# Edge counts stored as a low and a high bf16 part, and turned in bf16

### What is the reference?

```python
def sage_conv(h, W_l, b_l, W_r):
    aggr = segment_sum(h[src], dst, n) * inv_deg      # mean over incoming edges
    return aggr @ W_l + b_l + h @ W_r
for e in range(4):                                    # experts
    h = x
    for l in range(2):                                # layers
        h = relu(sage_conv(h, Wl[e, l], bl[e, l], Wr[e, l]))
out = sum over the top 2 experts of a node, weighted by softmax gates
x = layernorm(x + out)
x = layernorm(x + message_layer(x, edge_attr, src, dst))
```

### What does the change do?

The stored row of counts becomes two bf16 rows of the same total size: the low part, count - 256 * high, and the high part, round(count / 256). ScalarE scales the turned block by 1/256 and adds 12582912, which rounds to an integer; VectorE subtracts that number again (high part) and then computes the low part from PSUM, in three pieces. The copy on ScalarE alone is replaced by this. `turn_counts` becomes an fp32 transpose. In a slot, `turn_row` turns the low part in bf16, and adds the high part times 256 where the largest degree is over 128; a second flag tells this to TensorE.

```diff
@@ -42,6 +42,8 @@
 SLOTS = RANKS * TR
 RING = NT // 2
 EXACT = 2048.0
+
+WIDE, BASE16, MAGIC = 128.0, 256.0, 12582912.0
 ZV = 6
 
 
@@ -96,7 +98,7 @@
         INV = first.enter_context(nc.sbuf_tensor("INV", [P, NP], F32))
         AG1 = first.enter_context(nc.sbuf_tensor("AG1", [P, NP], F32))
     INVB = INV[:, :].bitcast(BF16)
-    AROW = sb("AROW", [P, NP], F32R)
+    AROW = sb("AROW", [P, 2, NP], BF16)
     ATS = sb("ATS", [P, NT, P], F32R)
     BB = sb("BB", [P, 2, D])
     BIASED1 = AG1[:, 0:2 * D].rearrange("p (a d) -> p a d", a=2)
@@ -127,13 +129,16 @@
     zero16 = sb("zero16", [P, P], BF16)
     before16 = sb("before16", [P, P], BF16)
     ident = sb("ident", [P, P])
-    identr = sb("identr", [P, P], F32R)
+    ident16, ident256 = sb("ident16", [P, P], BF16), sb("ident256", [P, P], BF16)
     maxdeg = sb("maxdeg", [P, 1])
-    large = sb("large", [P, 1], I32)
+    large = sb("large", [P, 2], I32)
     cnt = AGX[0:1, 1:3, :].rearrange("p t d -> p (t d)")[:, 0:NT * ET].rearrange("p (w k) -> p w k", w=NT)
     scratch_row = AG1[0:1, :]
     degf = AG1[:, :]
-    ROWS = X[:, 0:5, :].rearrange("p t d -> p (t d)").rearrange("p (a n) -> p a n", a=2)
+
+    SHIFTED = X[:, 0:5, :].rearrange("p t d -> p (t d)").rearrange("p (a n) -> p a n", a=2)
+    ROWS = X[:, 5:10, :].rearrange("p t d -> p (t d)").bitcast(BF16).rearrange("p (a h n) -> p a h n", a=2, h=2)
+    magic = sb("magic", [P, 1])
     blocks = sb("blocks", [1, 2, NT], I32)
 
     CH = sb("CH", [P, RANKS, NE, NT])
@@ -175,6 +180,7 @@
     gate_ps, gate_sub, gate_exp = sem("gate_ps"), sem("gate_sub"), sem("gate_exp")
     high_ready, low_ready, large_ready = sem("high_ready"), sem("low_ready"), sem("large_ready")
     agg_ps, agg_read = sem("agg_ps"), sem("agg_read")
+    shifted_ready, shifted_read, high_part = sem("shifted_ready"), sem("shifted_read"), sem("high_part")
     rows_ps, rows_ready, rows_stored = sem("rows_ps"), sem("rows_ready"), [sem(f"rows_stored{i}") for i in range(2)]
     chosen_ready, places_ps, entries_ready = sem("chosen_ready"), sem("places_ps"), sem("entries_ready")
     list_made, list_cleared, listed, list_loaded = sem("list_made"), sem("list_cleared"), sem("listed"), sem("list_loaded")
@@ -244,7 +250,7 @@
         weights(1, 0)
         for w in range(NT):
             sp.wait_ge(rows_ready, w + 1)
-            sp.dma_start(dram["counts"][w * P:(w + 1) * P, :], ROWS[:, w % 2, :]).then_inc(rows_stored[w % 2], 16)
+            sp.dma_start(dram["counts"][w * P:(w + 1) * P, :], ROWS[:, w % 2, :, :].rearrange("p h n -> p (h n)")).then_inc(rows_stored[w % 2], 16)
         sp.wait_ge(agg_ps, len(SPANS) * KT)
         for e in range(2, NE):
             weights(e, 0)
@@ -317,7 +323,7 @@
         pool.wait_ge(list_loaded, 16)
         for stored in rows_stored:
             pool.wait_ge(stored, 16 * (NT // 2))
-        fetch(AROW[:, :], dram["counts"].bitcast(F32R), 0, 0, arow_loaded)
+        fetch(AROW[:, :, :].rearrange("p h n -> p (h n)"), dram["counts"], 0, 0, arow_loaded)
         pool.wait_ge(h1_stored, 16 * NE * NT)
         for j in range(2):
             fetch(OWN[:, j, :], dram["hidden"], j, 1, own_loaded[j])
@@ -325,7 +331,7 @@
         for j in range(SLOTS):
             if j + 1 < SLOTS:
                 pool.wait_ge(turned_ps, j + 1)
-                fetch(AROW[:, :], dram["counts"].bitcast(F32R), j + 1, 0, arow_loaded)
+                fetch(AROW[:, :, :].rearrange("p h n -> p (h n)"), dram["counts"], j + 1, 0, arow_loaded)
             if 0 < j < SLOTS - 1:
                 pool.wait_ge(own_ps, j)
                 fetch(OWN[:, (j + 1) % 2, :], dram["hidden"], j + 1, 1, own_loaded[(j + 1) % 2])
@@ -371,10 +377,10 @@
 
             act.wait_ge(rows_ps, w + 1)
             if w > 1:
-                act.wait_ge(rows_stored[w % 2], 16 * (w // 2))
+                act.wait_ge(shifted_read, w - 1)
             for b, (t0, nt) in enumerate(SPANS):
-                last = nc.scalar.copy(ROWS[:, w % 2, t0 * P:(t0 + nt) * P], ps[:, b, 0:nt * P])
-            last.then_inc(rows_ready, 1)
+                last = nc.scalar.activation(SHIFTED[:, w % 2, t0 * P:(t0 + nt) * P], ps[:, b, 0:nt * P], ACT.Identity, bias=magic[:, :], scale=1.0 / BASE16)
+            last.then_inc(shifted_ready, 1)
 
         act.wait_ge(low_ready, 1)
         for w in range(KT):
@@ -473,7 +479,9 @@
         nc.vector.tensor_tensor(ind, ge[:, 0:NT, :], ge[:, 1:NT + 1, :], ALU.subtract).then_inc(ind_ready, 1)
         dve.wait_ge(iota_i, 1)
         dve.wait_ge(consts, 1)
-        nc.vector.tensor_copy(identr[:, :], ident[:, :])
+        nc.vector.tensor_copy(ident16[:, :], ident[:, :])
+        nc.vector.tensor_scalar(ident256[:, :], ident[:, :], BASE16, None, ALU.mult)
+        nc.vector.memset(magic[:, :], MAGIC)
         step(nc.vector.tensor_copy(iota16, iota32))
 
         dve.wait_ge(counts_ps, 1)
@@ -649,18 +657,36 @@
         step(nc.vector.tensor_copy(keep["present"][:, :, :], cnt))
         dve.wait_ge(degrees_read, NT)
         step(nc.vector.tensor_reduce(maxdeg[:, :], degf, AX.X, ALU.max))
-        nc.vector.tensor_scalar(large[:, :], maxdeg[:, :], EXACT, None, ALU.is_gt).then_inc(large_ready, 1)
+        nc.vector.tensor_scalar(large[:, 0:1], maxdeg[:, :], EXACT, None, ALU.is_gt)
+        nc.vector.tensor_scalar(large[:, 1:2], maxdeg[:, :], WIDE, None, ALU.is_gt).then_inc(large_ready, 1)
         step(nc.vector.tensor_scalar(INV[:, :], degf, 1.0, None, ALU.max))
         step(nc.vector.reciprocal(INV[:, :], INV[:, :]))
         step(nc.vector.tensor_scalar(degf, degf, 1.0, None, ALU.min))
         step(nc.vector.tensor_tensor(INV[:, :], INV[:, :], degf, ALU.mult))
 
         logits()
+
+        def parts(w):
+
+
+            dve.wait_ge(shifted_ready, w + 1)
+            if w > 1:
+                dve.wait_ge(rows_stored[w % 2], 16 * (w // 2))
+            nc.vector.tensor_scalar(ROWS[:, w % 2, 1, :], SHIFTED[:, w % 2, :], MAGIC, None, ALU.subtract).then_inc(high_part, 1)
+            dve.wait_ge(high_part, w + 1)
+            dve.sem_inc(shifted_read, 1)
+            for b, (t0, nt) in enumerate(SPANS):
+                here = slice(t0 * P, (t0 + nt) * P)
+                last = nc.vector.scalar_tensor_tensor(ROWS[:, w % 2, 0, here], ROWS[:, w % 2, 1, here], -BASE16, ps[:, b, 0:nt * P], ALU.mult, ALU.add)
+            last.then_inc(rows_ready, 1)
+
         n = 0
         for t0, nt in SPANS:
             for k in range(KT):
                 dve.wait_ge(agg_ps, n + 1)
                 nc.vector.tensor_tensor(AGX[:, k, t0 * P:(t0 + nt) * P], ps[:, 4 + n % 4, 0:nt * P], INV[:, t0 * P:(t0 + nt) * P], ALU.mult).then_inc(agg_read, 1)
+                if n < NT:
+                    parts(n)
                 n += 1
             if t0 == 0:
                 gates()
@@ -828,6 +854,7 @@
 
         pe.wait_ge(large_ready, 1)
         beyond = pe.value_load(large[0:1, 0:1], min_val=0, max_val=1)
+        wide = pe.value_load(large[0:1, 1:2], min_val=0, max_val=1)
 
         def sum_rows(k, bank, t0, nt, counts, dt):
 
@@ -851,17 +878,11 @@
         def turn_counts(w):
 
 
-            def blocks_of(counts, one):
-                for s in range(NT):
-                    mm = nc.tensor.matmul(ps[:, s // 4, s % 4 * P:(s % 4 + 1) * P], counts[:, s, w * P:(w + 1) * P], one, start=True, stop=True)
-                mm.then_inc(rows_ps, 1)
-
             if w > 0:
                 pe.wait_ge(rows_ready, w)
-            with pe.If(beyond < 1):
-                blocks_of(ATR, identr[:, :])
-            with pe.If(beyond > 0):
-                blocks_of(AT, ident[:, :])
+            for t in range(NT):
+                mm = nc.tensor.transpose(ps[:, t // 4, t % 4 * P:(t % 4 + 1) * P], AT[:, t, w * P:(w + 1) * P], ident[:, :])
+            mm.then_inc(rows_ps, 1)
 
         pe.wait_ge(low_ready, 1)
         n = 0
@@ -902,17 +923,19 @@
         def turn_row(j):
 
 
-            def blocks_of(counts, one):
+            def blocks_of(parts):
                 for s in range(NT):
-                    mm = nc.tensor.matmul(ps[:, 5 + s // 4, s % 4 * P:(s % 4 + 1) * P], counts[:, s * P:(s + 1) * P], one, start=True, stop=True)
+                    bank = ps[:, 5 + s // 4, s % 4 * P:(s % 4 + 1) * P]
+                    for h, one in parts:
+                        mm = nc.tensor.matmul(bank, AROW[:, h, s * P:(s + 1) * P], one, start=(h == 0), stop=(h == len(parts) - 1), skip_group_check=True)
                 mm.then_inc(turned_ps, 1)
 
             pe.wait_ge(arow_loaded, 16 * (j + 1))
             pe.sem_inc(waited_t, 1)
-            with pe.If(beyond < 1):
-                blocks_of(AROW, identr[:, :])
-            with pe.If(beyond > 0):
-                blocks_of(AROW[:, :].bitcast(F32), ident[:, :])
+            with pe.If(wide < 1):
+                blocks_of([(0, ident16[:, :])])
+            with pe.If(wide > 0):
+                blocks_of([(0, ident16[:, :]), (1, ident256[:, :])])
 
         def turn_own(j, half):
             pe.wait_ge(own_loaded[half], 8 * (j - half) + 16)
```

(2 more changed lines are left out.)

### What did one profiled run look like?

How to read it: one execution, slowest core, us unless ns; L and a number is a source line. 1 busy time by engine, 2 the same in 40 slices (tenths; PEclk the granted TensorE clock), 3 DMA queues, 4 the chain that set the end, 5 groups by cost and what they waited for, 6 DMA issues and landing times.

```text
span 1530.7 us, 26641 instructions
## 1 busy us (share of the span) xinstructions
PE 1430.9 (93%) x5972; PEld 787.1 (51%) x5983; DVE 931.0 (61%) x2457; ACT 508.8 (33%) x1039; POOL 407.1 (27%) x331
## 2 busy tenths in 40 slices
PE   7999999999999899999999399999999999999970
PEld 6998784444444566665666134444444444444430
DVE  7998633211100455665766677787786767667787
ACT  3011220000000555555555413234343534544411
POOL 0000005000000234332232464454455335434200
PEclk8999999999999999999999789999999999999995
DMA  4000242222021444333443255455354444443501
GB/s 144 0 0 0 110 158 103 98 64 103 35 89 42 159 122 133 110 121 112 146 136 117 81 148 158 130 153 156 120 155 144 132 117 148 149 125 113 172 1 67
DMA packets 96798, 167.28 MB, mean 109 GB/s; under 512 B 36398, under 2 KB 36649, under 8 KB 96685
## 3 DMA queue, kind: packets, MB, share of 16 engines
q1 hardware_dynamic: 50989, 90.27, 17.5%
q0 software_dynamic: 45696, 75.84, 17.4%
HBM read 139.83 MB, written 26.07 MB: 108 GB/s over the span
## 4 chain that ended last, share of the span: by engine, by line
PE 87%; DVE 3%; DMA 3%; issue 3%; POOL 1%; ACT 1%; DVEq 1%; ACTq 0%; SPq 0%; POOLq 0%
PE ps L1436 38%; PE ps L896 18%; PE ps L946 9%; PE ps L815 7%; PE ps L931 6%; PE ps L836 3%; PE ps L907 2%; DMA AROW<-counts,LIST 2%; DVE ROW L1202 1%; PE ps L797 1%; PE ps L978 1%; PE ps L856 1%; PE ps L816 1%; PE ps L921 1%; POOL X L1110 1%
## 5 line engine op out<-in xcount | busy, mean ns | idle before, releaser
L1436 PE MATMUL ps<-PR,S 125*128 125x512 f32 x1352 | 601.0, 604 | 27.8 <-ACTq L1297 23.1
L1436 PEld LDWEIGHTS ps<-PR,S 125*128 125x128 f32 x1352 | 249.8, 192 | 339.7 <-issue 339.7
L1106 POOL DMA_INDIRECT X<-x_mid,IDX x152 | 258.4, 1700 | 57.9 <-issue 40.5
L1135 DVE TENSOR_TENSOR PR<-X,X 125x256 f32 (+1 forms) x656 | 219.2, 410 | 84.9 <-PE ps L1437 78.3
L1135 DVE TENSOR_TENSOR PR<-X,shared_kept 125x256 f32 x640 | 218.7, 416 | 79.3 <-PE ps L1437 79.3
L687 DVE TENSOR_TENSOR RL<-H,RH 128x512 fp32r<-128x512 f32 x240 | 156.6, 684 | 103.2 <-ACT RH L400 86.5
L946 PE MATMUL ps<-W,shared_kept 128*128 x384 | 178.3, 597 | 1.1 <-ACT shared_kept L419 1.1
L675 DVE TENSOR_TENSOR AG<-ps,BB 128x512 f32<-128x512 f32 x40 | 27.6, 691 | 229.0 <-PE ps L896 229.0
L896 PE MATMUL ps<-W,shared_kept 128*128 128x512 f32 x320 | 142.4, 598 | 0.0
L896 PE MATMUL ps<-W,XT 128*128 128x512 f32 x320 | 140.6, 592 | 0.0
L931 PE MATMUL ps<-RH,ATS 128*128 128x512 f32 x240 | 116.2, 484 | 3.5 <-DVE RL L687 3.4
(11 more groups left out here) (215 smaller groups left out, 1243.5 us busy)
## 6 DMA issues: line engine op xcount, KB each, us to landing
shared_kept<-in_edge_attr SPq DMA_DIRECT2D x10, 2000.0 KB
X<-in_edge_attr SPq DMA_DIRECT2D x9, 2000.0 KB
hidden<-H SPq DMA_DIRECT2D x40, 256.0 KB, 2.0
W<-in_Wl SPq DMA_DIRECT2D x8, 1024.0 KB, 6.0
W<-in_Wr SPq DMA_DIRECT2D x8, 1024.0 KB, 8.6
BB<-in_bl SPq DMA_DIRECT2D x28, 256.0 KB, 4.3
counts<-X SPq DMA_DIRECT2D x10, 640.0 KB, 3.0
ROW<-x_mid SPq DMA_DIRECT2D x1, 2560.0 KB, 9.7
```

The lines of the kernel that those rows point to most:

```text
L1106: nc.gpsimd.indirect_dma_start(out=X1[half][0:EP, j, :], out_offset=None, in_=dram["x_mid"], in_offset=bass.IndirectOffsetOnAxis(ap=IDX[0: ...
L1135: ins = nc.vector.tensor_tensor(PR[c % 2][0:EP, tiles, j * EXT:(j + 1) * EXT], X1[half][0:EP, tiles, bass.ds(off[j], EXT)], X2[half][0:EP, ...
L1436: nc.tensor.matmul(bank, onehot, PR[c % 2][0:EP, j, :], start=False, stop=True, skip_group_check=True)
```

### How fast was the old version?

| what | value |
|---|---|
| median of three runs | 1533.33 us (1532.11 to 1533.35) |
| the profiled execution, its time | 1532.78 us |
| its span | 1530.7 us |
| mean granted TensorE clock | 0.965 |
| TensorE, VectorE, ScalarE busy | 93%, 61%, 33% |
| 164 to 224 us (neighbour sums, turns): TensorE, VectorE, ScalarE busy | 59.58, 23.93, 13.64 us |
| 500 to 840 us (slots): TensorE, VectorE, ScalarE busy | 330.00, 212.94, 188.08 us |
| a pass of VectorE over 128x1280 f32 in SBUF (L653) | 0.82 us |
| a pass of VectorE over 128x512 and 128x256 from PSUM (L663) | 0.69, 0.42 us |
| a round of aggregation and turn, 4 tiles and 2 tiles wide (from one L663 to the next) | 5.70, 3.51 us |
| L907, the turns in the slots | 240 matmuls, mean 285 ns |

### What was predicted before the run?

TensorE was taken to bound the kernel wherever the change acts. The terms 1.9 + 6 + 3.7 + 1 + 1.5 summed to 14.1 us more, giving 1547 us, range 1541 to 1553.

### Did it help?

Slower: a run takes 0.98% more time than it did.

The changed kernel takes 1547.99 us (median of four, 1546.08 to 1552.62) against 1533.34 us: ratio 1.0098, 95% interval 1.0081 to 1.0115. Its traced execution spans 1545.4 us, 14.7 us more than before.

The account below looks back on a forecast made before the run.

Parts of the forecast that it names:

- The turn behind the gates: Summing stage: gates hold VectorE 8.5 us between the parts of tiles 3 and 4, holding up turn 5; +6 us.
- The turn that waits for the first tile: Summing stage, start: VectorE's first parts ready near 178.6 us where TensorE wants them at 176.8; +1.9 us.
- The narrow rounds: Summing stage: two narrow rounds offer 2.4 us to hide 4.25 us of ScalarE and VectorE work; +3.7 us.
- Flags and fp32 turns: One more register load and flag, and ten fp32 turns of the counts; +1 us together.
- The slots: 24 slots: each turns 20 bf16 blocks in 1.12 us against 1.06 us for ten wide ones; +1.5 us.
- The way to the other side: Slots: small flag or bf16 turns halve their price, 13.7 us off, VectorE's waits mostly hidden, about 1524 us; faster 0.04.

### Why was the prediction right?

**The main cause, stated outright.** The change put VectorE into the hand-over that each turn of a tile of counts waits for, while VectorE had other work. That stage, the neighbour sums with the turns between them, grew from 61.4 to 73.0 us, in which TensorE waited 8.5 us for VectorE's low parts and ran one turn at half the clock behind the longest wait; 11.6 of the span's 14.7 us. With VectorE's parts taken out and the rows made by ScalarE alone, the stage took 61.1 us and the kernel 1537.55 us; with VectorE's gate computation cut into five pieces between the tiles, 67.1 us and 1541.60 us. The forecast was 1547 us, the measured time 1547.99 us.

**The turn behind the gates: +6 us forecast, 6.0 measured, of other parts.** VectorE works out the gates between the parts of two tiles, and turn 5 waits for the second. The forecast took 8.5 us for the gates. They took 7.2 us (196.0 to 203.25), since ScalarE's exponential came 0.30 us after VectorE asked for it, where VectorE had sat 1.56 us before. The round grew by 4.59 us only. The rest, 1.4 us, was the next round: TensorE had idled 4.4 us, its granted clock was 0.50 in the turn that followed, and this took 2.40 instead of 1.25 us. That term wasn't in the forecast; that this step's sum came out right is luck, since its two errors cancelled.

**The turn that waits for the first tile: +1.9 us forecast, +1.57 measured.** The forecast's own two ends, parts ready at 178.6 and wanted at 176.8 us, are 1.8 us apart. VectorE came to the first tile's parts only after its preparation of the inverse degrees, at 176.49 us, and was done at 179.1. TensorE waited 0.18 us only, because its first aggregation took 7.49 us instead of 6.20, at a granted clock of 0.59 instead of 0.73. With the gates in pieces that aggregation took 6.27 us and the wait was 1.34; the turn came at the same distance from the start of the aggregation, 13.45 against 13.47 us. It was read rightly that a start fixed by VectorE's earlier work hides under nothing.

**The narrow rounds: +3.7 us forecast, +4.26 measured.** These are the two rounds whose aggregation has two tiles. Forecast was a chain of 4.25 us from a turn's end to its rows, ScalarE and VectorE in series, behind an aggregation of 2.4 us. Measured: rounds of 5.6 us instead of 3.5, with a wait of 1.96 us each. The chain was right, 4.3 us (the turn ended at 226.12 by the profile, the rows were done at 230.41). What the forecast had too short is the time ahead of it: it counted a turn as 1.06 us, the distance to the next start, but the chain waits for the turn's end, 1.31 us after its start. VectorE's passes took 0.82 us over 1280 elements in SBUF and 1.62 us for the three over the same 1280 from PSUM, near the 0.82 and 1.7 us assumed. The Trainium skill, "VectorE: DVE Perf Modes", section "The perf-mode tier table", has `tensor_scalar` on fp32 in SBUF at twice the rate of `tensor_tensor` with an operand in PSUM. Taking the pass that makes the low part as one of two sources like the latter, the trace agrees: 0.64 against 1.27 ns an element.

**Flags and fp32 turns: +1 us forecast, about +0.2.** From the last product that builds the counts to the first aggregation it took 4.6 us instead of 3.9, in every trace with the two flags. The fp32 transposes cost nothing: where nothing held them up, ten took 1.01 us from start to start and the ten wide products had taken 1.06, up to 0.5 us less over ten turns. With the rows made by ScalarE alone the wide rounds took 5.66 us, against 5.70 before. The step assumed a price for a format, without a row that has one.

**The slots: +1.5 us forecast, +0.5 in the trace.** The premise that high parts are turned too, since a degree is over 128, held: 480 bf16 products ran in 24 turns, and 20 take 1.12 us. What failed is the price of the ten wide ones, 1.06 us, taken from the summing stage: in the slots they took 1.28 us (median), because the transposes behind them had to wait for VectorE's scaling of the neighbour sums. New in their place are short idle stretches ahead of the turn, 4.6 us in 16 slots, for which the profile shows no cause. From the last product with hidden rows to those transposes it is 1.81 us instead of 1.68 (medians), about 3 us over 24 slots. The whole stage moved by -0.2, +0.5 and +2.3 us in three traces with 20 products a turn, so the size of this term is known only to a microsecond or two, and that 1.5 us lies among them is luck.

**The way to the other side.** That half as many bf16 products would save 13.7 us and, with VectorE's waits mostly hidden, end at about 1524 us was the strongest way to a faster kernel. With low parts alone and VectorE's parts out, the kernel took 1527.35 us, 0.3% below the kernel before. The forecast had priced the removed products and not the work beside them: VectorE's scaling of the neighbour sums, 0.75 us a slot, shows as 15 us of waits, and the slots got 9.3 us shorter than with 20 products. The distance named above fell to 1.67 us and no further, the same as before the change.

**Open.** The kernel with ScalarE's rows is 3 to 7 us slower than the one before; 0.7 us of it is the flags. Its trace has 2.3 us more in the slots and 3.1 us more up to the last product that builds the counts, but single executions of one kernel differ by more than that. Where the rest lies isn't shown.

### What carries over to other kernels?

A second engine put into a hand-over that the bottleneck waits for is to be priced by where that engine is at each hand-over, not by its busy share: VectorE was busy 24 of 60 us here, and its 7.2 us of gates in one piece held up a turn by 4.4 us, while the same work in five pieces of at most 2.1 us, one a round, held up none. The shortest round decides whether a chain hides: a chain of 4.3 us went unseen behind an aggregation of 4.6 us and not behind one of 2.4. And before halving work on the bottleneck, look at what ends just before the next step starts, even where the profile shows no wait: in the slots VectorE's scaling ended 0.15 us ahead of it, and that was the next wait.

### What did the runs show of the hardware?

An idle stretch of 4.4 us cost a further 1.4 us: granted clock 1.00 before it, 0.50 in the turn behind it (2.40 against 1.25 us), 0.99 after. In the first aggregation the length of the low clock differed between executions with the same 3.7 us of idle ahead: 7.5 us for the 20 products in two kernels, 6.3 in three; where VectorE's work set the next turn, this changed nothing (13.47 and 13.45 us to that turn). Where nothing held them up, fp32 transposes of 128x128 ran at the full granted clock, 101 ns apart, and bf16 products of the same size with their own weight loads 56 ns apart, also as accumulating pairs into one place of PSUM.
